# Two layer norms applied on the scalar engine, and their statistics moved, in a graph attention plus GRU kernel

## The chip, the cores and the metric

The kernel runs on one core of a Trainium2 chip. The number that is compared is the device time of one execution in microseconds (us), and beside it stands the profile of one execution. Five engines work in their own instruction streams and meet only at semaphores: TensorE (PE, with its weight loads as PEld), VectorE (DVE), ScalarE (ACT), GpSimd (POOL) and SyncE (SP, which here only issues transfers).

## The reference

For each of 8 graphs with 1024 nodes and 128 features:

```python
h = jnp.maximum(_layernorm(x, axis=-1), 0.0)
x = x + _L0_gnn_ref(h, adj, L0_gnn_W, L0_gnn_a)
h = jnp.maximum(_layernorm(x, axis=-1), 0.0)
x = x + _L1_gnn_ref(h, adj, L1_gnn_weight, w_ih, w_hh, b_ih, b_hh)
return x
```

`_L0_gnn_ref` is an attention layer: scores `leaky_relu(e_i + e_j)` where `adj > 0`, a softmax over each row of 1024, the product with `h @ W`, and an ELU. `_L1_gnn_ref` is a GRU over the graph: three times `m = h @ weight[l]`, `aggr = A.T @ m`, and a GRU cell with the gates r, z and n. `_layernorm` is `(x - mean) / sqrt(var + 1e-5)` over the 128 features of a node.

## The kernel before

All is written out by hand: each engine has one list of instructions in a fixed order with explicit semaphores, so an instruction that waits holds back all that stands behind it on its engine. A graph ("batch") is a tile of 128 partitions x 8 blocks of nodes (`T = 8`, `TH = 4` blocks are a half) x 128 features.

The program is software-pipelined. `first()` sets up weights and runs the attention of batch 0. Then `body(b, ...)` runs eight times. It holds the three GRU layers of batch b, the attention of batch a = b + 1 between them (`attend`), and the first layer norm and score vectors of batch b + 2 (`prepare`, in bodies 0 to 5 only). Both halves (c = 0, 1) of each layer have their own steps.

- First layer norm of b + 2: `norm1` on DVE takes the statistics of the 8 blocks (`bn_stats`, `bn_aggr`), `rstd1` on POOL raises variance + eps to the power of -0.5, `norm1_apply` on DVE writes `h_nat = (x - mean) * rstd` block by block, `relu_h` on ACT takes its relu in one instruction. `dots_of` on POOL multiplies it with the two attention vectors, `sums_of_dots` on DVE adds up each row. A transfer through memory spreads one of the results over all partitions.
- Attention of a: `leaky_tile` (ACT), `away_tile`, `edge_tile`, `scores` (DVE: masks and row maximum), `exp_tile` (ACT), `probT_tile` (PE transposes, ACT copies), `agg_half` (PE, 8 matmuls into one bank, L928), `aggT_half` (ACT copy), `att_half` (PE, then DVE scales by 1/sum, L662, and takes the minimum with 0, L666), `elu_exp` (ACT), `x1_half` (DVE: max + exp, then - 1 + x, then statistics of the second norm).
- Second layer norm: `rstd2_half` (POOL), `norm2_apply` (DVE, L692, 4 blocks), `norm2_split` (DVE: a rounded high part and a low part, with the relu as a maximum), `h0T_half` (PE transposes, ACT copies with relu), `split_h` (POOL).
- GRU layer l of b: `neighbours` (PE, L966), `g_hi_half` (ACT), `g_lo_half` (DVE), `hn_of_h`, `rz_of_h`, `gates_g` (PE), `hnb_half`, `r_gate`, `z_gate` (ACT), `n_input` (DVE), `n_gate` (ACT), `z_times_h` (POOL), `new_h` (DVE, the new hidden state `hkT`), `h_back` (PE transposes), `hi_half` (ACT), `lo_half` (DVE).

The PSUM banks `ps_x0` and `ps_x1` are taken in turn by the pieces of the attention (`JOBS`). `bank_free` makes PE wait until the piece before the last has been read. So the second transposes of `probT_tile(a, 4)` wait for `aggT_half(a, 0)`, and the first of `probT_tile(a, 6)` for DVE's reading in `att_half(a, 0)`. In the same way `h_back(b, 1, 0)` writes the bank `ps_hn` and waits for `hnb_half(b, 1, 1)` on ACT.

Of the kernel before, what the change touches and what calls it, by code (L numbers as in the profile page):

```python
# [13 lines left out]
P = 128  # L14
# [8 lines left out]
def gat_gru_kernel(nc, x, adj, gat_w, gat_a, layer_w, w_ih, w_hh, b_ih, b_hh, out):  # L23
# [16 lines left out]
    with ExitStack() as ctx:  # L40
# [58 lines left out]
        xn2 = sb("xn2", [TH, F])  # L99
# [27 lines left out]
        stats_done, mv_done, vare_done = sem("stats_done"), sem("mv_done"), sem("vare_done")  # L127
        rstd_done, xn_done, h_done = sem("rstd_done"), sem("xn_done"), sem("h_done")
# [137 lines left out]
        def _(pool):  # L266
# [19 lines left out]

            def dots_of(b, par, k):
# [3 lines left out]
                if isinstance(b, int) and b == 0:  # L291
# [3 lines left out]
                pool.tensor_tensor(dots[k][:], h_nat[par][:], w_rep[:, k:k + 1, :].broadcast_to([P, T, F]), ALU.mult  # L295
                                   ).then_inc(dots_done, 1)

            def z_times_h(b, l, c):
# [59 lines left out]
        def _(act):  # L358
            def relu_h(b, par):

                act.wait_ge(xn_done, b + 1)
                act.activation(h_nat[par][:], h_nat[par][:], ACT.Relu).then_inc(h_done, 1)  # L362

            def row_of_ej(b, par):

                act.wait_ge(ej_ps, b + 1)
                if not (isinstance(b, int) and b == 0):
# [71 lines left out]
            def first():  # L439
                relu_h(0, 0)  # L440
                row_of_ej(0, 0)
                leaky_tile(0, 0, 0, True)
                for t in range(T):
# [5 lines left out]
                    if t == 2:  # L449
                        relu_h(1, 1)  # L450
# [5 lines left out]
                aggT_half(0, 0, 1, True)  # L456
# [708 lines left out]
```

## Time and profile before

| | |
|---|---|
| time, 3 runs | 748.39, 748.84 (median), 749.45 us |
| profiled execution | 749.25 us, its span 747.4 us |
| mean granted TensorE clock | 0.953 of full |
| busy, share of the span | PE 85%, PEld 64%, DVE 82%, ACT 55%, POOL 40% |
| chain that ended last | PE 59%, DVE 28%, ACT 5%, issue 3%, POOL 2%, DMA 1% |

The span runs from the first to the last instruction, and 1.85 us lie around it. The engines' busy shares are means over the whole; the chain says which engine's work the end followed from.

### The profile page before, as it was taken

What the parts mean: (1) busy time and instruction counts of PE and PEld (TensorE: products, weight loads), DVE (VectorE), ACT (ScalarE), POOL (GpSimd) and SP (SyncE); (2) the same over time, 40 slices, a digit from 0 to 9 for tenths busy, and PEclk for the clock granted to TensorE, in tenths of its full rate; (3) what the DMA queues carried; (4) which work ended last, traced back from release to release, by engine and by line L of the source; (5) the groups of instructions that cost most, each with busy time, mean ns of one, the idle gap of its engine ahead of it and who ended that gap; (6) DMA issues with size and microseconds to landing.
All of it is one profiled execution on the core that took longest, in us unless ns stands there. A gap on an engine that the chain in (4) does not pass through costs nothing.

```text
span 747.4 us, 8525 instructions
## 1 busy us (share of the span) xinstructions
PE 633.5 (85%) x2845; PEld 474.9 (64%) x2845; DVE 614.5 (82%) x1122; ACT 412.9 (55%) x657; POOL 296.3 (40%) x263
## 2 busy tenths in 40 slices
PE   2497998969987899869998699896998789997896
PEld 1276766657665776558775576665766577666675
DVE  6888988989799797997889978898979979668544
ACT  1583866437753476446754476643775347643443
POOL 3132436435164153542453433643516415225442
PEclk9999999979999799989999799997999979999999
DMA  6431220123301231003301132012330112000000
GB/s 204 141 113 57 85 96 17 57 57 94 105 2 56 84 113 58 28 29 113 113 29 49 43 106 91 23 57 57 93 105 3 55 57 85 1 1 26 4 1 28
DMA packets 28667, 47.38 MB, mean 63 GB/s; under 512 B 1672, under 2 KB 19408, under 8 KB 28624
## 3 DMA queue, kind: packets, MB, share of 16 engines
q1 hardware_dynamic: 28624, 46.84, 19.5%
q8 instruction: 23, 0.38, 0.2%
q14 instruction: 20, 0.16, 0.1%
HBM read 42.60 MB, written 4.23 MB: 63 GB/s over the span
## 4 chain that ended last, share of the span: by engine, by line
PE 59%; DVE 28%; ACT 5%; issue 3%; POOL 2%; DMA 1%; SPq 0%; DVEq 0%; ACTq 0%
PE ps_g L966 14%; PE ps_x L928 13%; PE ps_x L909 6%; DVE score L650 3%; DVE aggT L666 3%; DVE h_nat L619 3%; PE ps_r L975 2%; PE ps_r L977 2%; PE ps_r L976 2%; PE ps_z L976 2%; PE ps_z L975 2%; PE ps_z L977 2%; DVE nn L727 2%; DVE att L662 2%; ACT score L384 2%
## 5 line engine op out<-in xcount | busy, mean ns | idle before, releaser
L966 PE MATMUL ps_g<-edges,h_hi 128*128 128x512 f32 x384 | 162.5, 423 | 11.2 <-DVE h_lo L736 6.6
L966 PE MATMUL ps_g<-edges,h_lo 128*128 128x512 f32 x384 | 157.2, 409 | 0.0
L303 POOL TENSOR_SCALAR tz<-tz 128x512 f32<-128x512 f32 x48 | 31.3, 653 | 209.1 <-ACT tz L425 208.5
L384 ACT ACTIVATE score<-score,nmax 128x1024 f32<-128x1024 f32 x64 | 73.7, 1151 | 58.2 <-DVE nmax L650 57.2
L928 PE MATMUL ps_x<-probT,h_nat 128*128 128x512 f32 x224 | 98.9, 594 | 2.6 <-ACT probT L391 2.6
L966 PEld LDWEIGHTS ps_g<-edges,h_hi 128*128 128x128 f32 x384 | 76.8, 200 | 31.4 <-DVE h_lo L736 10.2
L650 DVE CUSTOM_DVE_ANT_0 score<-score,away 128x1024 f32<-128x1024 f32 x64 | 89.9, 1405 | 6.4 <-ACT score L378 5.5
L909 PE MATMUL ps_x<-ident,score 128*128 128x128 f32 x512 | 71.2, 281 | 28.3 <-DVE att L662 16.8
L909 PEld LDWEIGHTS ps_x<-ident,score 128*128 128x128 f32 x512 | 60.5, 145 | 42.7 <-issue 19.9
L966 PEld LDWEIGHTS ps_g<-edges,h_lo 128*128 128x128 f32 x384 | 76.2, 199 | 15.7
L391 ACT ACTIVATE probT<-ps_x 128x512 f32<-128x512 f32 x128 | 70.8, 593 | 23.7 <-PE ps_x L909 23.6
L378 ACT ACTIVATE score<-ej,ei 128x1024 f32<-128x1024 f32 x64 | 73.1, 1145 | 5.7 <-DMA ej<-ej_kept_at 5.7
L928 PEld LDWEIGHTS ps_x<-probT,h_nat 128*128 128x128 f32 x224 | 41.9, 190 | 52.9 <-issue 46.9
L635 DVE TENSOR_SCALAR away<-adj_in 128x1024 bf16<-128x1024 int32 x64 | 64.1, 1001 | 0.0
L711 DVE TENSOR_TENSOR g_lo<-ps_g,g_hi 128x512 fp32r<-128x512 f32 x48 | 32.2, 684 | 34.4 <-ACT g_hi L411 34.4
L641 DVE TENSOR_SCALAR edges<-adj_in 128x1024 fp32r<-128x1024 int32 x64 | 60.4, 953 | 0.0
L318 POOL TENSOR_TENSOR hT_lo<-hkT,hT_hi 128x512 fp32r<-128x512 f32 x32 | 56.8, 1774 | 2.7
L909 PE MATMUL ps_hn<-ident,hkT 128*128 128x128 f32 x96 | 17.5, 314 | 45.8 <-DVE hkT L730 45.8
L295 POOL TENSOR_TENSOR dots<-h_nat,w_rep 128x1024 f32<-128x1024 f32 x16 | 39.8, 2506 | 41.3 <-ACT h_nat L362 41.3
L727 DVE SCALAR_TENSOR_TENSOR nn<-tz,nn 128x512 f32<-128x512 f32 x48 | 41.0, 854 | 16.9 <-ACT nn L431 16.9
L431 ACT ACTIVATE nn<-tr,vec 128x512 f32<-128x512 f32 x48 | 34.7, 723 | 35.7 <-DVE tr L720 35.7
L717 DVE SCALAR_TENSOR_TENSOR tr<-tr,hnb 128x512 f32<-128x512 f32 x48 | 40.6, 845 | 15.4 <-ACT tr L421 15.4
(134 smaller groups left out, 1342.9 us busy)
## 6 DMA issues: line engine op xcount, KB each, us to landing
adj_in<-in_adj SPq DMA_DIRECT2D x64, 512.0 KB, 3.3
x_nat<-in_x SPq DMA_DIRECT2D x8, 512.0 KB, 4.3
ej<-ej_kept_at SPq DMA_DIRECT2D x8, 512.0 KB, 3.5
out<-nn SPq DMA_DIRECT2D x16, 256.0 KB, 2.4
probT<-in_L_gnn_weight SPq DMA_DIRECT2D x1, 192.0 KB
probT<-in_L_gnn_w_ih SPq DMA_DIRECT2D x1, 192.0 KB
probT<-in_L_gnn_w_hh SPq DMA_DIRECT2D x1, 192.0 KB
ej_kept_at<-ej_row SPq DMA_DIRECT2D x8, 4.0 KB
```

Of the source, the lines that this page charges most:

```text
L318: pool.tensor_tensor(hT_lo[:, cols(c)], h[:, cols(c)], hT_hi[:, cols(c)], ALU.subtract).then_inc(hT_lo_done, 1)
L378: act.activation(score[t % U][:], ej[:], ACT.Prelu, bias=ei[par][:, t:t + 1], alpha=SLOPE).then_inc(leaky_done, 1)
L384: act.activation(score[t % U][:], score[t % U][:], ACT.Exp, bias=nmax[:, t:t + 1], scale=-1.0, accum_out=rowsum[:, t:t + 1]).then_inc(exp_ ...
L391: act.activation(probT[:, k * TH:(k + 1) * TH, tile_cols(t % TH)], bank_of("probT", 2 * t + k, par)[:].rearrange("p (j i) -> p j i", j=TH) ...
L635: dve.tensor_scalar(away[t % 2][:], adj_in[t % TA][:], 0.0, -K, ALU.is_le, ALU.mult).then_inc(away_done, 1)
L641: dve.tensor_scalar(edges[par][:, t, :], adj_in[t % TA][:], 0.0, None, ALU.not_equal).then_inc(edges_done, 1)
L650: dve.tensor_tensor_reduce(u[:], u[:], away[t % 2][:], -1.0, FLT_BIG, ALU.add, ALU.min, nmax[:, t:t + 1]).then_inc(max_done, 1)
L717: dve.scalar_tensor_tensor(pre[c][:], tr[c][:], 1.0, hnb[c][:], ALU.add, ALU.mult).then_inc(rh_done, 1)
L727: dve.scalar_tensor_tensor(nn[c][:], tz[c][:], 1.0, nn[c][:], ALU.subtract, ALU.mult).then_inc(zn_done, 1)
L909: last = pe.transpose(dst[:, tile_cols(t)], src, ident[:])
L928: last = pe.matmul(bank_of("agg", c, par)[:], h_nat[par][:, j, :], probT[:, j, :], start=(j == 0), stop=(j == T - 1))
L966: last = pe.matmul(ps_g[c][:], part[:, s, :], edges[par][:, s, cols(c)], start=(s == 0 and part is h_hi), stop=(s == T - 1 and part is h_lo))
```

## The change

On DVE, `norm1_apply` and `norm2_apply` are gone, and so are the relu on ACT and the minimum with 0 of the ELU. ACT writes both normalized tensors itself, a block of 128 columns at a time, as `Relu(scale * x + bias)` with scale = rstd and bias = shift, two columns with one value per partition. POOL works out `shift = -mean * rstd` with two more small instructions in each `rstd`. `norm1(b + 2)` on DVE moves from layer 1 to layer 0 (ahead of `scores(a, 4)`), `rstd1` with it, and `h_tiles` on ACT stands in layer 1 ahead of `aggT_half(a, 0)`. The ELU is written as max(v, 0) - 1 + min(exp(v), 1) with v - 1 kept, so that DVE has two passes. The products stay on POOL under another name. Cut to its core:

```diff
-            def rstd_of(dst, var, k, got, n, added, done):
-                wait_apart(pool, (got, n))
-                pool.tensor_scalar(dst, var, LN_EPS, 1.0, ALU.add, ALU.mult).then_inc(added, 1)
+            def rstd_of(dst, minus, mean_var, k, n, added, powered, done):
+                pool.tensor_scalar(dst, mean_var[:, :, 1], LN_EPS, 1.0, ALU.add, ALU.mult).then_inc(added, 1)
+                pool.tensor_scalar(minus, mean_var[:, :, 0], -1.0, 0.0, ALU.mult, ALU.add)
                 pool.wait_ge(added, n)
-                pool.tensor_tensor(dst, dst, minus_half[:, 0:k], ALU.pow).then_inc(done, 1)
+                pool.tensor_tensor(dst, dst, minus_half[:, 0:k], ALU.pow).then_inc(powered, 1)
+                pool.wait_ge(powered, n)
+                pool.tensor_tensor(minus, minus, dst, ALU.mult).then_inc(done, 1)
...
-            def relu_h(b, par):
-                act.wait_ge(xn_done, b + 1)
-                act.activation(h_nat[par][:], h_nat[par][:], ACT.Relu).then_inc(h_done, 1)
+            def h_tiles(b, par):
+                act.wait_ge(rstd_done, b + 1)
+                if b > 1:
+                    act.wait_ge(agg_ps, b * 2 - 2)
+                for t in range(T):
+                    last = act.activation(h_nat[par][:, t, :], x_nat[par][:, t, :], ACT.Relu, bias=shift[:, t:t + 1],
+                                          scale=rstd[:, t:t + 1])
+                last.then_inc(h_done, 1)
+            def h0_half(b, par, c):
+                n = b * 2 + c + 1
+                act.wait_ge(rstd2_done, n)
+                if n > 1:
+                    act.wait_ge(h0T_ps, n - 1)
+                    act.wait_ge(h0_lo_done, n - 1)
+                for t in range(TH):
+                    last = act.activation(h0[:, t, :], x1[par][:, c * TH + t, :], ACT.Relu, bias=shift2[:, t:t + 1],
+                                          scale=rstd2[:, t:t + 1])
+                last.then_inc(h0_done, 1)
...
-                act.wait_ge(attmin_done, b * 2 + c + 1)
-                act.activation(att_e[:], att_e[:], ACT.Exp).then_inc(atte_done, 1)
+                act.wait_ge(att_done, b * 2 + c + 1)
+                act.activation(att_e[:], att[:], ACT.Exp, bias=1.0).then_inc(atte_done, 1)
...
-                                             rinv[:, c * TH + t:c * TH + t + 1], None, ALU.mult)
+                                             rinv[:, c * TH + t:c * TH + t + 1], -1.0, ALU.mult, ALU.add)
-                dve.tensor_scalar(att_e[:], att[:], 0.0, None, ALU.min).then_inc(attmin_done, 1)
...
-                dve.scalar_tensor_tensor(att[:], att[:], 0.0, att_e[:], ALU.max, ALU.add).then_inc(elu_done, 1)
+                dve.scalar_tensor_tensor(x1[par][:, ts, :], att_e[:], 1.0, x_nat[par][:, ts, :], ALU.min,
+                                         ALU.add).then_inc(elu_done, 1)
                 dve.wait_ge(elu_done, n)
-                dve.scalar_tensor_tensor(x1[par][:, ts, :], att[:], -1.0, x_nat[par][:, ts, :], ALU.add,
+                dve.scalar_tensor_tensor(x1[par][:, ts, :], att[:], -1.0, x1[par][:, ts, :], ALU.max,
                                          ALU.add).then_inc(x1_done, 1)
```

Where things now stand on ACT, in layer 1 of a body (`score,rowsum` is `exp_tile`, `aggT<-ps_x` is `aggT_half(a, 0)`, `hnb` is `hnb_half(b, 1, 1)`). Before:

```order
L378 ACTIVATE score<-ej,ei 128x1024
L384 ACTIVATE score,rowsum<-score,nmax 128x1024
L399 ACTIVATE aggT<-ps_x 128x512
L416 ACTIVATE hnb<-ps_hn,b_hn 128x512
L391 ACTIVATE probT<-ps_x 128x4x128 x2
```

With the change:

```order
L399 ACTIVATE score<-ej,ei 128x1024
L405 ACTIVATE score,rowsum<-score,nmax 128x1024
L369 ACTIVATE h_nat<-x_nat,shift,rstd 128x128 x8
L420 ACTIVATE aggT<-ps_x 128x512
L437 ACTIVATE hnb<-ps_hn,b_hn 128x512
L412 ACTIVATE probT<-ps_x 128x4x128 x2
```

The eight blocks of `h_nat` have come in ahead of `aggT` and `hnb`; `relu_h` (L362) stood in layer 2 before.

The second place is DVE between layers 0 and 1 (`ISA score,nmax` is `scores(a, 4)`, behind it `g_lo_half` of layer 1). Before:

```order
L635 TENSOR_SCALAR away<-adj_in 128x1024
L641 TENSOR_SCALAR edges<-adj_in 128x1024
L650 ISA score,nmax<-score,away 128x1024
L650 ISA nmax 128x1
L711 TENSOR_TENSOR g_lo<-ps_g,g_hi 128x512 x2
```

With the change:

```order
L652 TENSOR_SCALAR away<-adj_in 128x1024
L658 TENSOR_SCALAR edges<-adj_in 128x1024
L632 BN_STATS stats<-x_nat 128x6 x8
L638 BN_AGGR mv<-stats 128x2 x8
L668 ISA score,nmax<-score,away 128x1024
L668 ISA nmax 128x1
L719 TENSOR_TENSOR g_lo<-ps_g,g_hi 128x512 x2
```

The 16 statistics instructions have moved up by three tiles of the attention, ahead of `scores(a, 4)` and `g_lo`.

The third place is ACT in layer 2, from the last `g_hi` on (`h<-` is `h0_half`, the rest as above). Before:

```order
L411 ACTIVATE g_hi<-ps_g 128x512
L399 ACTIVATE aggT<-ps_x 128x512
L369 ACTIVATE ej_row<-ps_x 8x128
L407 ACTIVATE h0T<-ps_x 128x512
L421 ACTIVATE tr<-ps_r,b_rz 128x512
L403 ACTIVATE aggT<-aggT 128x512
L425 ACTIVATE tz<-ps_z,b_rz 128x512
```

With the change:

```order
L432 ACTIVATE g_hi<-ps_g 128x512
L381 ACTIVATE h<-x_0,shift,rstd 128x128 x4
L420 ACTIVATE aggT<-ps_x 128x512
L390 ACTIVATE ej_row<-ps_x 8x128
L424 ACTIVATE aggT<-att 128x512
L428 ACTIVATE h0T<-ps_x 128x512
L442 ACTIVATE tr<-ps_r,b_rz 128x512
L446 ACTIVATE tz<-ps_z,b_rz 128x512
```

Four blocks of `h0` have come in ahead of `aggT_half(a, 1)`, and the exponential of the ELU (`aggT<-aggT`, now `aggT<-att`) now stands ahead of `h0T_half` and `r_gate`. The second `h0_half` stands behind `z_gate(b, 2, 1)` and ahead of the last `n_gate`. On DVE in layer 2, `sums_of_dots` (now `dots`) stands ahead of `x1_half(a, 0)` instead of behind it, and `x1_half(a, 1)` ahead of `n_input(b, 2, 0)` instead of behind it.

## Rows read from the trace of the kernel before

**Rows 1.** The page, part 1: busy us, share of the span, instructions.

```profile
PE 633.5 (85%) x2845; PEld 474.9 (64%) x2845; DVE 614.5 (82%) x1122; ACT 412.9 (55%) x657; POOL 296.3 (40%) x263
```

**Rows 2.** Waits of PE: line, waited for; total us, times, longest.

```profile
PE ps_hn L909 <- DVE hkT L730: 45.8, 7, 7.1
PE ps_x L909 <- DVE att L662: 16.8, 6, 2.8
```

**Rows 3.** Timeline of POOL, `rstd1` of bodies 2 and 3: start, us, engine, instruction, idle before.

```profile
291.46 0.20 POOL L277 TENSOR_SCALAR rstd<-mv 128x8 f32<-128x8 f32 x1 [5.94 <-DVE mv L610]
...
380.23 0.20 POOL L277 TENSOR_SCALAR rstd<-mv 128x8 f32<-128x8 f32 x1 [5.94 <-DVE mv L610]
```

**Rows 4.** Timeline of PE, body 2 (start, us, instruction, idle before).

```profile
292.37 0.60 PE L909 MATMUL ps_hn<-ident,hkT 128*128 128x128 f32 x4
...
306.59 1.06 PE L909 MATMUL ps_x<-ident,score 128*128 128x128 f32 x8 [2.80 <-DVE att L662]
...
319.25 1.05 PE L949 MATMUL ps_x<-w,aggT 128*128 128x128 f32 x8
...
334.12 1.12 PE L909 MATMUL ps_hn<-ident,hkT 128*128 128x128 f32 x4 [7.08 <-DVE hkT L730]
...
335.88 1.06 PE L909 MATMUL ps_r<-ident,hkT 128*128 128x128 f32 x4
```

**Rows 5.** Groups of instructions by form: count, busy us, mean ns, idle before.

```profile
L391 ACT ACTIVATE probT<-ps_x 128x512 f32<-128x512 f32 x128 | 70.8, 593 | 23.7 <-PE ps_x L909 23.6
L425 ACT ACTIVATE tz<-ps_z,b_rz 128x512 f32<-128x512 f32 x48 | 33.1, 689 | 0.2
L403 ACT ACTIVATE aggT<-aggT 128x512 f32<-128x512 f32 x16 | 10.1, 633 | 7.0 <-DVE aggT L666 7.0
L362 ACT ACTIVATE h_nat<-h_nat 128x1024 f32<-128x1024 f32 x8 | 8.4, 1055 | 12.7 <-DVE h_nat L619 12.7
L666 DVE TENSOR_SCALAR aggT<-att 128x512 f32<-128x512 f32 x16 | 22.5, 1404 | 0.5
L692 DVE TENSOR_SCALAR xn<-x,mv,rstd 128x128 f32<-128x128 f32 x64 | 27.2, 489 | 5.9 <-POOL rstd L279 5.9
L675 DVE SCALAR_TENSOR_TENSOR x<-att,x_nat 128x512 f32<-128x512 f32 x16 | 11.1, 692 | 0.5
L279 POOL TENSOR_TENSOR rstd<-rstd,minus_half 128x4 f32<-128x4 f32 x16 | 16.2, 1011 | 1.3
```

**Rows 6.** Timeline of DVE, body 2.

```profile
277.22 1.21 DVE L650 CUSTOM_DVE_ANT_0 score<-score,away 128x1024 f32<-128x1024 f32 x1
...
289.05 1.64 DVE L606 BATCH_NORM_STATS2 stats<-x_nat 128x6 f32<-128x128 f32 x8
...
293.75 0.69 DVE L736 TENSOR_TENSOR h_lo<-ps_hn,h_hi 128x512 fp32r<-128x512 f32 x1 [2.38 <-ACT h_hi L436]
...
302.10 3.10 DVE L619 TENSOR_SCALAR h_nat<-x_nat,mv,rstd 128x128 f32<-128x128 f32 x8
```

**Rows 7.** Timeline of ACT, layer 1 of body 2.

```profile
289.17 1.15 ACT L384 ACTIVATE score<-score,nmax 128x1024 f32<-128x1024 f32 x1 [2.94 <-DVE nmax L650]
...
290.32 0.57 ACT L399 ACTIVATE aggT<-ps_x 128x512 f32<-128x512 f32 x1
290.80 0.68 ACT L416 ACTIVATE hnb<-ps_hn,b_hn 128x512 f32<-128x512 f32 x1
```

**Rows 8.** Timeline of POOL, the products of body 2.

```profile
306.36 4.91 POOL L295 TENSOR_TENSOR dots<-h_nat,w_rep 128x1024 f32<-128x1024 f32 x2 [3.05 <-ACT h_nat L362]
```

**Rows 9.** Timeline of PE, the end of body 6 (one without `prepare`).

```profile
685.78 0.66 PE L909 MATMUL ps_hn<-ident,hkT 128*128 128x128 f32 x4 [3.35 <-DVE hkT L730]
```

**Rows 10.** Windows: stretch, length, busy by engine, granted clock (PEclk), DMA share, GB/s.

```profile
307.00:309.00 2.00, 2.00 (x16) 1.78 (x15) 2.00 (x2) 1.09 (x2) 2.00 (x2) 1.00 0.00 0
...
334.00:339.50 5.50, 5.38 (x19) 4.80 (x20) 5.43 (x9) 1.64 (x2) 2.21 (x2) 0.51 0.16 48
...
688.00:690.00 2.00, 1.82 (x4) 1.49 (x5) 1.32 (x3) 0.00 (x0) 1.88 (x2) 0.50 0.14 42
```

More of the change, by code:

```diff
@@ L74, in gat_gru_kernel @@
         rstd = sb("rstd", [T])
+        shift = sb("shift", [T])
         h_nat = [sb(f"h_nat{i}", [T, F]) for i in range(2)]
-        dots = [sb(f"dots{k}", [T, F]) for k in range(2)]
+        dot = [sb(f"dot{k}", [T, F]) for k in range(2)]
         ei = [sb(f"ei{i}", [T]) for i in range(2)]
@@ L340, in body @@
                     split_h(b, l + 1, 1)
+                    if prepare and l == 0:
+                        rstd1(b + 2)
                 if prepare:
-                    dots_of(b + 2, par, 1)
-                    dots_of(b + 2, par, 0)
+                    products(b + 2, par, 1)
+                    products(b + 2, par, 0)
                 if attend:
@@ L439, in first @@
             def first():
-                relu_h(0, 0)
+                h_tiles(0, 0)
                 row_of_ej(0, 0)
@@ L449, in first @@
                     if t == 2:
-                        relu_h(1, 1)
+                        h_tiles(1, 1)
                     if t == TH + 2:
@@ L514, in body @@
                     exp_tile(a, 6)
+                if prepare:
+                    h_tiles(b + 2, par)
+                if attend:
                     aggT_half(a, a_par, 0)
@@ L533, in body @@
                 hnb_half(b, 2, 0)
-                if prepare:
-                    relu_h(b + 2, par)
                 if attend:
@@ L541, in body @@
                 if attend:
+                    h0_half(a, a_par, 0)
                     aggT_half(a, a_par, 1)
@@ L554, in body @@
                 z_gate(b, 2, 1)
+                if attend:
+                    h0_half(a, a_par, 1)
                 n_gate(b, 2, 1)
@@ L611, in norm1, with dots @@
                 last.then_inc(mv_done, 1)
-            def norm1_apply(b, par, first=False):
-                dve.wait_ge(rstd_done, b + 1)
-                if not first:
-                    dve.wait_ge(agg_ps, b * 2 - 2)
-                for t in range(T):
-                    last = dve.tensor_scalar(h_nat[par][:, t, :], x_nat[par][:, t, :], mv[:, t, 0:1], rstd[:, t:t + 1],
-                                             ALU.subtract, ALU.mult)
-                last.then_inc(xn_done, 1)
-            def sums_of_dots(b, par):
-                dve.wait_ge(dots_done, b * 2 + 1)
-                if not (isinstance(b, int) and b == 0):
-                    dve.wait_ge(ej_ps, b)
-                dve.tensor_reduce(ej_col[:], dots[1][:], AxisListType.X, ALU.add).then_inc(e_done, 1)
-                dve.wait_ge(dots_done, b * 2 + 2)
-                dve.tensor_reduce(ei[par][:], dots[0][:], AxisListType.X, ALU.add).then_inc(e_done, 1)
+            def dots(b, par):
+                for n, (k, dst) in enumerate(((1, ej_col), (0, ei[par]))):
+                    dve.wait_ge(dots_done, b * 2 + n + 1)
+                    if n == 0 and b > 0:
+                        dve.wait_ge(ej_ps, b)
+                    dve.tensor_reduce(dst[:], dot[k][:], AxisListType.X, ALU.add).then_inc(e_done, 1)
             def away_tile(b, par, t):
@@ L802, in body @@
                     edge_tile(a, a_par, 4)
+                if prepare:
+                    norm1(b + 2, par)
+                if attend:
                     scores(a, 4)
@@ L815, in body @@
                     scores(a, 6)
-                if prepare:
-                    norm1(b + 2, par)
                 if attend:
@@ L954, in h0T_half @@
                 bank_free("h0T", c, b)
-                pe.wait_ge(xn2_done, b * 2 + c + 1)
-                transposes(bank_of("h0T", c, par), [xn2[:, t, :] for t in range(TH)], h0T_ps)
+                pe.wait_ge(h0_done, b * 2 + c + 1)
+                transposes(bank_of("h0T", c, par), [h0[:, t, :] for t in range(TH)], h0T_ps)
             def neighbours(b, par, l, k, c, tiles=range(TH)):
```

118 lines of the change are left out of this document (55 added, 63 removed).

## The prediction

> **What bounds the kernel now.** I read the busy shares first: PE 85% and DVE 82%, with ACT at 55% and POOL at 40% [rows 1]. No engine is full, so the order of the four lists decides. The waits of PE come next. Its largest are for DVE: 45.8 us in 7 waits at the end of a body, where the last hidden state `hkT` is late, and 16.8 us in 6 waits, one in each body with `prepare`, where PE can't reuse a bank before DVE has read the attention result (L662) [rows 2]. The two `rstd1` of bodies 2 and 3 are 88.8 us apart [rows 3]: this is the period, and six bodies repeat it. The timelines of one period show both waits: 2.80 us before 306.59 and 7.08 us before 334.12 [rows 4]. The first ends with DVE's path `scores(a, 7)` - `norm1_apply`, 3.10 us from 302.10 [rows 6] - L662.
>
> So the change aims at the right engine. What decides is what it puts in the way elsewhere: ACT is in order, and both new steps stand ahead of copies that PE waits for.
>
> **Price of a block on ACT.** No row shows an ACT instruction of 128 columns with a scale and a bias column, so I build it. The copy of 512 columns takes 593 ns, the tanh of 512 with a bias column 689 [rows 5]: a column operand costs 96 ns. Without one, 512 columns take 633 and 1024 take 1055 [rows 5]: 0.82 ns a column, so 128 columns take 633 - 384 x 0.82 = 317 ns. I price the scale column like the bias column: 317 + 192 = 510 ns. Instructions in a row overlap by some 0.1 us (aggT starts at 290.32 and lasts 0.57, hnb starts at 290.80 [rows 7]), so a block costs 0.40 us, `h_tiles` 3.2 us and an `h0_half` 1.6 to 1.7 us. The bounds: with a free scale column 0.30 a block (2.4 and 1.2 us), with no overlap 0.51 (4.1 and 2.0 us). I take the middle value because the operand is of the same kind as the one measured.
>
> ScalarE: Activation LUTs in the Trainium skill (What ACT_TABLE_LOAD costs) gives 186 ns + 0.833 ns a column, 93 ns more for each pointer operand, and an overlap of 93 ns. The bias part agrees with this trace (96 ns); the scale part no row here shows. By that page a block is an estimated 479 - 93 = 386 ns, and the sum comes out as mine within 1 us. Its rules for kernel authors speak against the change: relu, add and multiply belong on VectorE.
>
> **Layer 1: lost on ACT and DVE, before anything is won.** `norm1` costs DVE 2.3 us (from 289.05 to 291.37, where the idle 2.38 before 293.75 begins [rows 6]). Before, that work was nearly free: DVE was waiting for ACT right behind it. Now it stands ahead of `scores(a, 4)` at 277.22 [rows 6], where DVE has no idle time up to there, so `scores(a, 4)` is 2.2 us late. Queued behind it on DVE are both `g_lo` of layer 1, `scores(a, 5)` and `scores(a, 6)`. On ACT everything from `exp_tile(a, 4)` follows 2.2 us later, and `exp_tile(a, 6)`, before at 289.17 [rows 7], ends its wait for DVE at 291.4. Then come the 3.2 us of `h_tiles`, whose own input (`rstd1` on POOL) is ready long before. So `aggT_half(a, 0)` and `hnb_half(b, 1, 1)`, before at 290.32 and 290.80, start at 295.7 and 296.2: 5.4 us late.
>
> Who waits: PE. The second transposes of `probT_tile(a, 4)` need the first and `h_back(b, 1, 0)`, before at 292.37 [rows 4], needs the second. `hnb` ended at 291.48, so 0.9 us of slack are taken off: `h_back` starts at 296.9, 4.5 us late. `gates_g(b, 1, 1)`, the gates on ACT, `new_h(b, 1, 1)` and `scores(a, 7)` all follow at + 4.5.
>
> **Given back.** DVE no longer has the 3.1 us of `norm1_apply` between `scores(a, 7)` and L662: L662 is at + 1.5, and the PE work of 306.59 at 308.2, + 1.6, with its wait of 2.80 gone because PE itself is late. L666 (mean 1404 ns, stretched by POOL: the same work alone is far shorter) goes too, but the time behind it was ACT's, so the second aggregation starts at + 1.35.
>
> **Layer 2, first half.** POOL's products can't start earlier although `h_nat` is ready: they stand behind `split_h(b, 2, 1)`, which needs the late `hkT`. They started at 306.36 and took 4.91 us [rows 8]; now 308 to 312.7. DVE waits for them, since the sums now stand ahead of `x1_half(a, 0)`: 1.1 us for the second sum, 0.6 for `g_lo`, 1.4 for two passes of 692 ns [rows 5] and 1.2 for the statistics of half a batch make 317.1. POOL's `rstd2` has two small instructions more, 0.2 us and a semaphore each, beside the power's 1011 ns [rows 5]: 1.9 instead of 1.3 us and some 0.3 of port wait. `h0_half(a, 0)` runs from 319.3 to 321.0, and `aggT_half(a, 1)` is behind it, although its aggregation is done at 319.1. PE's `att_half(a, 1)`, before at 319.25 [rows 4], starts at 321.6: + 2.35.
>
> **Layer 2, second half: the gain.** Before, from 319.25 to the last `h_back` at 335.88 were 16.6 us [rows 4]. DVE now drops L666 and the four blocks of L692 (64 of them cost 27.2 us [rows 5]). But it runs through ACT more often: L662 done 2.3 us after the start; exponential 0.65; two passes with POOL in between 1.8; statistics 1.3; `n_input(b, 2, 0)` 1.4; on ACT `n_gate`, `hnb`, r, z, each 0.6 to 0.7 like the 689 of [rows 5], 2.6; then 0.7 until POOL has `rstd2`; `h0_half(a, 1)` 1.7; the last `n_gate` 0.6; `new_h` twice in part, 2.1: together 15.2. So 1.4 us are won, and the body ends at + 2.35 - 1.4 = **+ 1.0 us** (0.3 to 1.6 by how POOL and DVE share). The clock changes little: PE's 5.5 us from 334 ran at 0.51 [rows 10], and a wait of 5 us instead of 7 is still longer than the 3.35 of [rows 9], after which 688 to 690 was at 0.50 [rows 10], 1.2 GHz.
>
> **The ends.** Start: the relu goes through POOL and ACT before DVE's row sums, but DVE no longer stands 2.1 us in `norm1_apply`, some 1.4 won; `h_tiles(1, 1)` takes 2.2 us more of ACT where ACT is the bound, and the last half norm is 0.5 to 1 late: together an estimated + 1. Body 6 has neither `norm1` nor `h_tiles`: the tail's gain counts alone, - 1.0, and without the wait of 3.35 us the clock is kept, worth another 0.8: - 1.8. Body 7 is unchanged.
>
> **Sum.** 6 x 1.0 + 1 - 1.8 = + 5 us on the profiled execution's span of 747.4, which is 752.4; its own time was 749.25, 0.4 above the median of 748.84. Predicted: **754 us**, + 0.7%. What a measurement here can tell from no change is about 0.2%, 1.5 us.
>
> **Rivals.**
> 1. *The lists wait as said, slower*: 749.5 to 759. Chance 0.50.
> 2. *The blocks are cheap, faster.* If the scale column is free, a block costs 0.30: 0.8 less in `h_tiles` and 0.4 in each `h0_half`, all of it on the path, 1.6 a body. + 1.0 becomes - 0.6, the start and body 6 give - 2.5: 749.25 - 3.6 - 2.5 = 743. It decides from about 0.34 us a block downwards. For it: DVE loses some 9 us of work a body, and the second wait of PE, the largest, is the one that it ends. Against: the 96 ns of the bias column. Chance 0.25.
> 3. *The clock falls in the middle of the body.* PE now waits 2.8 us for `aggT` and, after four transposes, again for `hnb`. A wait of 2.80 left 307 to 309 at 1.00, one of 3.35 led to 0.50 [rows 9, 10]. If the clock falls to 1.2 GHz here, some 3 us of matmuls take twice as long for 1.5 us of work: 6 x 1.5 = 9 us more, 763. Chance 0.10. It also happens with blocks of 0.51, where `h_tiles` is 0.9 longer.
> 4. *It balances*: DVE's port waits and ACT's delays cancel within 0.2%, 747.3 to 750.3. Chance 0.15.
>
> The range reaches from rival 2 to rival 3: 743 to 763; the first case alone is 749.5 to 759. Faster by over 0.2%: 0.27 (rival 2 and a little of 4's edge). Same: 0.15. Slower: 0.58.
>
> **What would show it.** Right: a block of `h_nat` on ACT lasts about 0.50 and they start 0.40 apart; `aggT_half(a, 0)` comes 5 us later in its period, PE waits there for ACT some 2.8 us in six bodies, and the 2.80 for L662 is gone; in layer 2 PE waits about 1 us for `aggT_half(a, 1)` behind `h0_half(a, 0)`; the wait for `hkT` shrinks from 7.1 to some 5 us; the period is 89.8. Wrong: blocks 0.30 apart; or `norm1` in layer 0 delays nothing because DVE had caught up; or the tail from `att_half(a, 1)` to the last `h_back` is well under 15 us, since I priced POOL against DVE and that is the least certain term.

## The result and the profile after

The changed kernel took 754.93 us (median of 4 runs, 754.46 to 755.19) against 748.69 for the kernel before in the same comparison: ratio 1.0081, 95% interval 1.0064 to 1.0099, slower by 0.8%. In a second comparison (the last experiment) the same kernel took 752.33 us (9 runs, 748.51 to 756.38) against 749.13: ratio 1.0042, interval 1.0020 to 1.0064. So the change costs 0.4 to 0.8%, and the spread between its own runs is a part of the finding. One run of experiment 9 (835.54 us at a mean granted clock of 0.751, where its other nine lie between 745.76 and 751.39) is left out of its range and ratio.

The page of the changed kernel, busy time and the chain that ended last:

```profile
span 752.7 us, 8600 instructions
...
PE 641.6 (85%) x2845; PEld 472.7 (63%) x2845; DVE 532.2 (71%) x978; ACT 451.2 (60%) x777; POOL 327.7 (44%) x311
...
PE 39%; DVE 21%; POOL 15%; ACT 14%; issue 8%; DMA 1%; SPq 0%; DVEq 0%; POOLq 0%; ACTq 0%
```

Beside [rows 1], DVE lost 82 us of work, ACT and POOL gained 38 and 31, and the span grew by 5.3. Work that leaves an engine is no gain by itself. The waits of PE (line, waited for; total us, times, longest) say where it went:

```profile
PE ps_hn L910 <- DVE hkT L738: 29.0, 7, 4.7
PE ps_x L910 <- ACT aggT L420: 15.1, 6, 2.5
...
PE ps_x L950 <- ACT aggT L420: 4.9, 6, 0.9
```

Beside [rows 2]: the wait for L662 is gone (16.8 us), that for `hkT` is 16.8 us shorter, and nearly all of the 20.0 us of waiting for `aggT` is new. These three together are 13.6 us less, and yet the kernel is slower, for two reasons. The three are not all of PE's idle time: span less busy time is 113.9 us before and 111.1 after, only 2.8 less, because waits for the exponential, for `g_lo`, for `tr` and for `h` grew or came in. And the same 2845 matmuls are shown busy for 8.1 us more (641.6 against 633.5), some of it at the lower clock. A wait also shrinks when PE itself is late, as the one for L662 did, and then nothing is won.

One period on ACT, body 2 (start, us, instruction, idle before):

```profile
297.21 1.15 ACT L405 ACTIVATE score<-score,nmax 128x1024 f32<-128x1024 f32 x1 [2.94 <-DVE nmax L668]
...
298.36 3.17 ACT L369 ACTIVATE h_nat<-x_nat,shift,rstd 128x128 f32<-128x128 f32 x8
301.44 0.57 ACT L420 ACTIVATE aggT<-ps_x 128x512 f32<-128x512 f32 x1
301.92 0.67 ACT L437 ACTIVATE hnb<-ps_hn,b_hn 128x512 f32<-128x512 f32 x1
...
326.10 1.65 ACT L381 ACTIVATE h<-x,shift,rstd 128x128 f32<-128x128 f32 x4 [5.39 <-POOL shift L276]
327.65 0.57 ACT L420 ACTIVATE aggT<-ps_x 128x512 f32<-128x512 f32 x1
```

The eight blocks of `h_tiles` stand between the exponential and the copy that PE waits for, behind an idle time of 2.94 us in which they could have run. The group of the `h0_half` blocks by form (count, busy us, mean ns):

```profile
L381 ACT ACTIVATE h<-x,shift,rstd 128x128 f32<-128x128 f32 x64 | 26.3, 482 | 45.4 <-POOL shift L276 45.4
```

PE in the same body, the new wait and a matmul behind it:

```profile
302.07 0.66 PE L910 MATMUL ps_x<-ident,score 128*128 128x128 f32 x4 [2.52 <-ACT aggT L420]
...
305.38 0.63 PE L976 MATMUL ps_in<-g_hi,cT_hi 128*128 128x512 f32 x1
```

The last row lasts 0.63 us where matmuls of this form take 0.40 elsewhere. The windows of 3 us at this place in the six bodies with `prepare` (stretch, length, busy by engine, granted clock before the DMA share) show why:

```profile
123.27:126.27 3.00, 3.00 (x12) 2.58 (x11) 0.69 (x1) 2.03 (x4) 0.00 (x0) 0.52 0.00 0
212.30:215.30 3.00, 2.21 (x13) 1.83 (x14) 0.23 (x1) 2.94 (x7) 0.00 (x0) 1.00 0.02 5
302.77:305.77 3.00, 3.00 (x11) 2.46 (x12) 1.39 (x2) 2.09 (x5) 0.00 (x0) 0.64 0.03 5
392.28:395.28 3.00, 2.21 (x13) 1.83 (x14) 0.23 (x1) 2.94 (x7) 0.00 (x0) 1.00 0.00 0
481.67:484.67 3.00, 2.20 (x13) 1.82 (x14) 0.21 (x1) 2.94 (x7) 0.00 (x0) 1.00 0.00 0
570.79:573.79 3.00, 2.21 (x13) 1.83 (x14) 0.22 (x1) 2.94 (x7) 0.00 (x0) 1.00 0.00 0
```

In bodies 0 and 2 the granted clock fell towards 0.50 (1.2 GHz) behind the wait for `aggT`; in the other four, with the same wait, it stayed at 1.00 (2.4 GHz).

**Where the 5.3 us of span are.** I divide the traces where PE gets `hkT` at the end of each body (the row of PE in `ps_hn` behind its wait for `hkT`) and subtract. Starts in us:

```
end of body             0       1       2       3       4       5       6      end
before             156.57  245.38  334.12  422.88  511.63  600.35  685.78   747.4
changed            162.72  251.86  341.90  431.85  521.27  610.37  693.65   752.7
changed, 2nd trace 159.02  248.28  338.33  428.37  517.80  606.89  690.16   749.2
```

- Start and body 0: + 6.15 (second trace + 2.45).
- Bodies 1 to 5: + 3.87 together (+ 4.09). Bodies 1, 4 and 5 took 89.1 to 89.4 instead of 88.8; bodies 2 and 3, the body of a fall and the one behind it, took 90.04 and 89.95.
- Body 6, and from there to the end: - 2.15 and - 2.57 (- 2.16 and - 2.58).

**Lists and clock, taken apart.** Bodies 1 to 6 begin at the lower clock, and how long it stays there differs. The windows from 4 to 6 us behind the beginning of a body, body 4 of the kernel before (its other bodies read 0.69 too), then bodies 1 to 5 of the changed one:

```profile
426.88:428.88 2.00, 2.00 (x8) 1.58 (x7) 2.00 (x2) 0.00 (x0) 0.99 (x1) 0.69 0.68 192
...
166.72:168.72 2.00, 2.00 (x10) 1.62 (x9) 2.00 (x2) 0.00 (x0) 0.99 (x1) 0.91 0.70 193
255.86:257.86 2.00, 2.00 (x10) 1.64 (x9) 2.00 (x2) 0.00 (x0) 1.00 (x1) 1.00 0.70 191
345.90:347.90 2.00, 2.00 (x6) 1.55 (x5) 2.00 (x4) 0.00 (x0) 0.98 (x1) 0.50 0.71 195
435.85:437.85 2.00, 2.00 (x9) 1.60 (x8) 2.00 (x4) 0.00 (x0) 0.98 (x1) 0.78 0.70 192
525.27:527.27 2.00, 2.00 (x10) 1.65 (x9) 2.00 (x2) 0.00 (x0) 0.99 (x1) 0.95 0.71 195
```

DVE's last `edges` ahead of the moved statistics, 31 us into the body and ahead of all that the change moved there, shows what this is worth: in bodies 1 to 5 it starts 0.56 and 0.65 us earlier, 0.30 later, 0.25 and 0.56 earlier than in the kernel before, counted from the body's beginning, in the order of these clocks. Less this offset, the bodies cost + 0.89, + 1.95, + 0.89, + 0.92 and + 0.94 us. So the lists cost 0.9 us in a body, the fall in the middle of body 2 another 1.05, and the clock at the beginnings gives 1.7 back in all.

### The profile page after: what moved, and what is told of

It is laid out like the page before. It is cut to its first block, busy times and chain, and to the rows that moved or that the text cites. A ratio compares the mean times of both kernels' runs of the same rounds, so it can differ in the third digit from the quotient of the medians.

```text
span 752.7 us, 8600 instructions
## 1 busy us (share of the span) xinstructions
PE 641.6 (85%) x2845; PEld 472.7 (63%) x2845; DVE 532.2 (71%) x978; ACT 451.2 (60%) x777; POOL 327.7 (44%) x311
## 4 chain that ended last, share of the span: by engine, by line
PE 39%; DVE 21%; POOL 15%; ACT 14%; issue 8%; DMA 1%; SPq 0%; DVEq 0%; POOLq 0%; ACTq 0%
PE ps_g L967 11%; PE ps_x L910 5%; POOL dot L299 3%; ACT h_nat L369 3%; PE ps_x L929 3%; DVE hkT L738 3%; DVE nn L735 3%; POOL hT_lo L322 3%; POOL zh L309 3%; DVE away L652 2%; DVE score L668 2%; ACT score L405 2%; PE ps_hn L910 2%; POOL hT_hi L319 2%; POOL rstd L274 2%
## 5 line engine op out<-in xcount | busy, mean ns | idle before, releaser
L967 PE MATMUL ps_g<-edges,h_hi 128*128 128x512 f32 x384 | 160.6, 418 | 8.9 <-DVE h_lo L744 6.6
L967 PE MATMUL ps_g<-edges,h_lo 128*128 128x512 f32 x384 | 154.8, 403 | 0.0
L307 POOL TENSOR_SCALAR tz<-tz 128x512 f32<-128x512 f32 x48 | 29.7, 618 | 224.4 <-ACT tz L446 224.4
L910 PE MATMUL ps_x<-ident,score 128*128 128x128 f32 x512 | 73.8, 285 | 29.5 <-ACT aggT L420 15.1
L725 DVE SCALAR_TENSOR_TENSOR tr<-tr,hnb 128x512 f32<-128x512 f32 x48 | 35.7, 743 | 30.8 <-ACT tr L442 30.6
L381 ACT ACTIVATE h<-x,shift,rstd 128x128 f32<-128x128 f32 x64 | 26.3, 482 | 45.4 <-POOL shift L276 45.4
L658 DVE TENSOR_SCALAR edges<-adj_in 128x1024 fp32r<-128x1024 int32 x64 | 50.8, 803 | 0.0
L271 POOL TENSOR_SCALAR rstd<-mv 128x4 f32<-128x4 f32 (+1 forms) x24 | 12.4, 518 | 87.1 <-DVE mv L702 51.0
```

The costliest lines, as they stand in the source:

```text
L658: dve.tensor_scalar(edges[par][:, t, :], adj_in[t % TA][:], 0.0, None, ALU.not_equal).then_inc(edges_done, 1)
L725: dve.scalar_tensor_tensor(pre[c][:], tr[c][:], 1.0, hnb[c][:], ALU.add, ALU.mult).then_inc(rh_done, 1)
L910: last = pe.transpose(dst[:, tile_cols(t)], src, ident[:])
L967: last = pe.matmul(ps_g[c][:], part[:, s, :], edges[par][:, s, cols(c)], start=(s == 0 and part is h_hi), stop=(s == T - 1 and part is h_lo))
```

## The experiments

In each comparison the kernel before ran beside: 748.55, 749.75 and 749.13 us. A period is the mean distance of the powers in `rstd1`: 88.8 before, 89.8 in the changed kernel.

**1. The price of a block.** The scale column is left out of both ACT norms, so the multiplication by `rstd` isn't done.

```diff
-  last = act.activation(h_nat[par][:, t, :], x_nat[par][:, t, :], ACT.Relu, bias=shift[:, t:t + 1],
-                        scale=rstd[:, t:t + 1])
+  last = act.activation(h_nat[par][:, t, :], x_nat[par][:, t, :], ACT.Relu, bias=shift[:, t:t + 1])
```

> The changed kernel, but both norms on ACT leave out the multiplication by rstd (the scale column; the output differs by it), all instructions and waits else as they are. First theory, that the cost lies in the length of the blocks at the places where PE waits behind ACT: a block starts 0.30 instead of 0.40 us after the one before, h_tiles lasts 2.4 instead of 3.2 us, an h0_half 1.2 instead of 1.65, and a body loses 1.6 us of path and its fall of the clock in the middle: 743 to 746 us. Rival, that the statistics moved ahead of scores(a, 4) are the loss: the blocks matter little and it stays at 752 to 755.

745.69 us (744.87 to 746.59), ratio 0.9956 (0.9941 to 0.9971). Its row on ACT and its wait on PE:

```profile
291.96 2.43 ACT L369 ACTIVATE h_nat<-x_nat,shift 128x128 f32<-128x128 f32 x8
...
PE ps_x L908 <- ACT aggT L418: 10.7, 6, 1.8
```

Eight blocks take 0.74 us less, 0.09 a block, so the scale column costs what the bias column does. The wait for `aggT` shrinks by 0.73, just that. The period is 88.7, the clock falls in the middle of none of the six bodies, and the kernel is faster than before. Rival 2 of the prediction had its direction right and its size nearly (743 forecast, on 1.6 us a body where the period lost 1.1), but its premise was false.

**2. The blocks where ACT idles.**

```diff
+ if prepare:
+     h_tiles(b + 2, par)
+ if attend:
      exp_tile(a, 6)
- if prepare:
-     h_tiles(b + 2, par)
- if attend:
      aggT_half(a, a_par, 0)
```

> The changed kernel with one swap on ACT: the eight blocks of h_nat ahead of exp_tile(a, 6) instead of behind it. There ACT idles 2.94 us for DVE. First theory, that the blocks cost because of what stands behind them: they fit the idle time, aggT_half(a, 0) comes 3 us earlier, PE's wait of 2.5 us for it and the fall of the clock vanish, and the period shortens by 2 to 4 us: 733 to 743 us. Rival, that the blocks cost what they last wherever they stand: 752 to 755.

732.24 us (729.79 to 734.25), ratio 0.9775 (0.9750 to 0.9800). ACT in body 2:

```profile
287.50 3.19 ACT L369 ACTIVATE h_nat<-x_nat,shift,rstd 128x128 f32<-128x128 f32 x8
290.57 1.15 ACT L405 ACTIVATE score<-score,nmax 128x1024 f32<-128x1024 f32 x1
...
291.71 0.59 ACT L420 ACTIVATE aggT<-ps_x 128x512 f32<-128x512 f32 x1
```

The idle 2.94 us before the exponential is filled, PE's wait of 2.5 us for this `aggT` is gone, and the period is 86.2. Against the changed kernel, and counted as above, body 4 is 3.0 us shorter by its lists and another 1.0 by the clock at its beginning. The same 3.2 us of work cost 20 us of time more or less, by the place of one call.

**3. The statistics moved alone.** The kernel before, with `norm1` and `rstd1` at their new places and everything else as before.

```diff
@@ DVE, layer 1
+ if prepare:
+     norm1(b + 2, par)
  if attend:
      scores(a, 4)
@@ POOL
-     if prepare and l == 1:
-         rstd1(b + 2)
...
+     if prepare and l == 0:
+         rstd1(b + 2)
```

> The kernel before with only the statistics of batch b + 2 (norm1 on DVE) and rstd1 on POOL moved to layer 0; norms applied on DVE as before. First theory: scores(a, 4) to scores(a, 6) and exp_tile(a, 6) are 2.2 us late, 0.9 us of slack are taken off, a body is 1.4 us longer: 755 to 759 us. Rival, that DVE's idle time behind it absorbs the 2.2 us: 747 to 750.

760.28 us (759.81 to 762.62), ratio 1.0157 (1.0138 to 1.0175): + 11.7 us, above the expected 6 to 10. PE's large waits and two windows of body 1, then the same two of body 2:

```profile
PE ps_hn L910 <- DVE hkT L730: 45.9, 7, 7.1
PE ps_x L910 <- DVE att L662: 16.8, 6, 2.8
...
222.17:225.17 3.00, 2.58 (x12) 2.23 (x13) 2.97 (x4) 1.39 (x4) 2.81 (x2) 0.70 0.00 0
225.17:228.17 3.00, 3.00 (x14) 2.49 (x13) 3.00 (x3) 1.84 (x4) 2.09 (x1) 0.73 0.00 0
312.54:315.54 3.00, 2.42 (x18) 2.23 (x19) 2.97 (x4) 1.36 (x3) 2.65 (x2) 1.00 0.00 0
315.54:318.54 3.00, 2.58 (x12) 1.53 (x10) 3.00 (x4) 2.09 (x4) 2.25 (x1) 1.00 0.00 0
```

Both old waits are as long as in [rows 2]; everything in between is late. The period is 90.8, 2.0 longer, but that mean joins two kinds of body. In bodies 0, 1, 3 and 5 the clock fell for some 5 us near the end of layer 1, where it had not before; bodies 1, 3 and 5 took 91.6 to 91.7 us. Bodies 2 and 4 took 89.5 and 89.3: no fall, and the clock was back about 1 us of work sooner at their beginning. By the order of the lists alone the row of PE behind the wait for L662 is 1.6 to 1.9 us late in either kind (body 1: + 1.86; body 2: + 0.75, where it had been 1.03 ahead), against 1.4 expected; the fall of body 1 adds 1.05. So the 2.2 us of `norm1` come through almost whole, and the clock decides in which bodies they show.

**4. The two-pass ELU alone**, on the kernel before: the minimum on DVE goes, two passes are left behind the exponential as before, and the rest of the change is left out.

```diff
- dve.tensor_scalar(att_e[:], att[:], 0.0, None, ALU.min).then_inc(attmin_done, 1)
...
+ dve.scalar_tensor_tensor(x1[par][:, ts, :], att_e[:], 1.0, x_nat[par][:, ts, :], ALU.min, ALU.add)
```

> The kernel before with only the ELU in two passes (the minimum with 0 on DVE gone, the exponential taken from v - 1 with bias 1). First theory: the minimum of the second half, 0.78 us, is on the path to the last hidden state, that of the first half hides behind the port waits for POOL's products: 0 to 0.8 us a body less, 744 to 749 us. Rival, that both minima (2.55 and 0.78 us) are on the path: 735 to 740 us.

747.02 us (744.77 to 749.59, 10 runs), ratio 0.9980 (0.9962 to 0.9998). The group of DVE's first pass behind the exponential in the kernel before, then the first and the second in this one:

```profile
L673 DVE SCALAR_TENSOR_TENSOR att<-att,aggT 128x512 f32<-128x512 f32 x16 | 18.5, 1159 | 0.8 <-ACT aggT L403 0.8
...
L671 DVE SCALAR_TENSOR_TENSOR x<-aggT,x_nat 128x512 f32<-128x512 f32 x16 | 32.7, 2046 | 1.1 <-ACT aggT L403 1.1
...
L674 DVE SCALAR_TENSOR_TENSOR x<-att,x 128x512 f32<-128x512 f32 x16 | 11.1, 692 | 0.5
```

Two passes of the same form take 2046 and 692 ns. In body 2 the first lasts 2.87 us beside POOL's products in the first half, as L666 had lasted 2.55 there against 0.78 in the second half. The 22.5 us of L666 left, and 14.2 came back in the pass that took its place (18.5 before, 32.7 now); DVE's busy time fell by 8.4 us and the kernel's by 1.5.

**5. The second `aggT` ahead of `h0_half`.**

```diff
+ aggT_half(a, a_par, 1)
  h0_half(a, a_par, 0)
- aggT_half(a, a_par, 1)
```

> The changed kernel with one exchange on ACT: aggT(a,1) stands ahead of h0_half(a,0) instead of behind it. In the changed kernel PE waits 4.9 us in six bodies (0.8 each) in ps_x for aggT, behind the 1.65 us of h0_half, which itself had waited 5.4 us for the second norm's shift. First theory: the wait for the second aggT is a small cost of its own, on top of the h_tiles; it goes, h0_half starts at most 0.6 us later, and a body gets 0.3 to 0.8 us shorter: 750 to 753 us. Rival, that the second layer norm's chain decides and this wait is hidden behind it: no change, 754 to 756.

755.76 us (753.94 to 758.69), ratio 1.0090 (1.0061 to 1.0119), with the median inside what the changed kernel itself shows: the rival was right. PE's 0.8 us for this copy go, and in body 4 `att_half(a, 1)` is 1.2 us earlier. But 4 us behind it PE now waits 0.66 us for `tr`, and from there on all but 0.27 us of the gain is lost; 0.24 of these 0.27 us are the clock at the body's beginning. So the chain of the second norm, not this copy, decides there.

**6. `x1_half` ahead of the sums.**

```diff
- if prepare:
-     dots(b + 2, par)
  g_lo_half(b, 2, 0)
  if attend:
      x1_half(a, a_par, 0)
+ if prepare:
+     dots(b + 2, par)
```

> The changed kernel with one exchange on DVE: x1_half(a,0) with its statistics stands ahead of the two sums of the score products (dots). In the changed kernel the two sums wait 1.06 and 1.17 us in each body for POOL's products, and x1, rstd2 and h0_half stand behind them. First theory: h0_half is up to 2.2 us less late, of which about 0.9 reaches the wait for aggT(a,1), so a body gets 0.5 to 1 us shorter: 749 to 752 us. Rival, that only the h_tiles ahead of exp6 set the body's length: 754 to 756. A second rival: the sums come later, the next ej row with them, and the start of the next body's scores is late: 756 to 760.

746.41 us (745.94 to 748.24), ratio 0.9964 (0.9948 to 0.9981): 8.5 us less than the first measurement of the changed kernel, 5.9 less than the second, where 3 to 6 were expected. The rows of DVE in the changed kernel that this addresses:

```profile
317.07 1.22 DVE L647 TENSOR_REDUCE ej_col<-dot 128x8 f32<-128x1024 f32 x1 [1.06 <-POOL dot L299]
319.46 1.22 DVE L647 TENSOR_REDUCE ei<-dot 128x8 f32<-128x1024 f32 x1 [1.17 <-POOL dot L299]
...
321.19 0.68 DVE L689 SCALAR_TENSOR_TENSOR x<-aggT,x_nat 128x512 f32<-128x512 f32 x1
```

All periods are now 88.6 to 88.8, some 0.5 less than a period of the changed kernel without a fall of the clock, and the clock falls in the middle of no body. Counted as above, body 4 is 1.05 us shorter by its lists and 0.42 longer at its beginning, where the clock comes back later. So the exchange was worth the upper end of what was expected. The rest of the difference goes with the absent falls and a shorter start (157.75 us to the end of body 0, against 162.72 and 159.02). PE's wait for `aggT` in front of that place is still 2.5 us in all six:

```profile
PE ps_x L911 <- ACT aggT L420: 15.1, 6, 2.5
```

**7 and 8. Combinations.** Number 7 has the moves of 2 and 6, number 8 the move of 5 as well.

> Both moves: h_tiles ahead of exp6 on ACT, and x1_half(a,0) ahead of the two sums on DVE. With the h_tiles away from the wait, 732.2 us was measured; there POOL's products start early, so the sums wait little and the second exchange is worth less than in the changed kernel. First theory: 0 to 0.6 us a body, 728 to 732 us. Rival, that the wait for the second aggT is the next thing that sets the body in both: 0.7 to 1 us a body, 726 to 728 us.

> All three moves: h_tiles ahead of exp6, x1_half(a,0) ahead of the sums, aggT(a,1) ahead of h0_half(a,0). First theory: once h_tiles stand where ACT idles, the remaining wait for aggT(a,1) is 5.5 us in all, and taking it away gives 0.3 to 0.8 us a body against the kernel with the h_tiles moved alone: 727 to 731 us. Rival, that the second norm's chain decides: the same as with h_tiles moved alone, 731 to 733.

Number 7: 725.55 us (723.39 to 727.32), ratio 0.9682 (0.9660 to 0.9704), period 85.0. Number 8: 731.97 us (729.86 to 733.81), ratio 0.9768, period 86.3. So 7 beat both of its expectations and 8 missed its first one: the third move loses 6.4 us. ACT in the corresponding body, of 7 and then of 8:

```profile
308.03 1.65 ACT L381 ACTIVATE h<-x,shift,rstd 128x128 f32<-128x128 f32 x4 [4.22 <-POOL shift L276]
310.37 0.60 ACT L420 ACTIVATE aggT<-ps_x 128x512 f32<-128x512 f32 x1 [0.69 <-PE ps_x L930]
```

```profile
313.68 0.60 ACT L420 ACTIVATE aggT<-ps_x 128x512 f32<-128x512 f32 x1 [6.55 <-PE ps_x L930]
314.17 1.64 ACT L381 ACTIVATE h<-x,shift,rstd 128x128 f32<-128x128 f32 x4
```

In 8 ACT waits 6.55 us for PE with `h0_half` standing behind. Counted from the power of its body (274.87 and 278.17), `h0_half` starts at 33.2 in 7 and at 36.0 in 8. DVE's `split_h0` and all behind it follow. Where the copy's input came early (number 5) the exchange was free; where the norm's comes early it isn't.

**9 and 10. The blocks on the other side of the copy**: `h_tiles` behind `aggT_half(a, 0)` and `hnb_half(b, 1, 1)`; number 10 has the move of 6 as well.

```diff
- if prepare:
-     h_tiles(b + 2, par)
  if attend:
      aggT_half(a, a_par, 0)
  hnb_half(b, 1, 1)
+ if prepare:
+     h_tiles(b + 2, par)
```

> The changed kernel with the h_tiles moved to the other side of the wait: behind aggT(a,0) and hnb(1,1) on ACT, where the probT copy and the gates of the second half of layer 1 stand behind them. First theory (what costs is that aggT stands behind 3.2 us of h_tiles; the copy of h_nat is not needed before POOL's products, which start 12 us later): PE's waits for aggT of 15.1 us go, the probT copy is 3.2 us late instead and has about 3 us of matmuls ahead of it, so a body gets 1 to 2.5 us shorter: 739 to 749 us. Rival, that 3.2 us of ACT time cost the same at any place of this stretch, since the gates of layer 1 stand behind them too: 752 to 757 us.

> The kernel with the h_tiles behind hnb(1,1), and x1_half(a,0) ahead of the two sums on DVE. The second exchange was worth 8.5 us in the changed kernel and 6.7 us beside the h_tiles ahead of exp6. First theory: it is worth 5 to 9 us here too, since h0_half stands behind the sums whatever the h_tiles do. Rival, that with the h_tiles late, the products and so the sums bound the end of the body: 0 to 3 us.

Number 9: 748.56 us (745.76 to 751.39 in nine runs), ratio 0.9986 (0.9969 to 1.0004), at the upper edge of its first theory's range. Number 10: 747.53 us (745.19 to 751.10), ratio 0.9984 (0.9961 to 1.0006), 1.0 us from 9, so its rival was right. The waits of PE in 9:

```profile
PE ps_g L967 <- DVE h_lo L744: 20.3, 15, 2.3
...
PE ps_x L950 <- ACT aggT L420: 5.7, 7, 0.9
```

The 15.1 us for `aggT` went and 13.7 came back for `h_lo` (6.6 in the changed kernel): ACT's copy `h_hi`, the input of `h_lo`, now stands behind the blocks. On this side 3.2 us cost nearly the same, 4 to 6 us less in all, since layer 1's chain runs through ACT again right behind; of the three places tried only the one with the idle time is free.

**11. The changed kernel once more.**

> The changed kernel once more, with a second trace. The first one shows the granted clock at its lower level for some 3 us in the middle of two of six bodies. If the kernel sits at the edge where PE's wait of 2.5 us lets the clock fall or not, another trace shows another number or other bodies of it, at the same time within 1 us; if something in those two bodies does it, they are again bodies 0 and 2. The time: 754 to 756 us.

752.33 us, 748.51 to 756.38 in 9 runs. Windows at the corresponding place of its bodies 1, 2 and 3:

```profile
209.20:212.20 3.00, 2.71 (x15) 2.23 (x16) 0.69 (x1) 2.94 (x6) 0.00 (x0) 1.00 0.00 0
298.25:301.25 3.00, 2.69 (x13) 2.21 (x14) 0.69 (x1) 2.73 (x6) 0.00 (x0) 0.82 0.02 5
387.81:390.81 3.00, 2.71 (x12) 2.21 (x13) 0.44 (x1) 2.36 (x5) 0.00 (x0) 0.68 0.00 0
```

Bodies 2 and 3 this time instead of 0 and 2, so it varies from execution to execution which body falls. Body 2 is in every such pair, in the traces of experiments 5 and 10 too (bodies 2 and 5 in both); whether that is chance is open. That the time would be the same within 1 us was wrong: the spread here is 8 us in 9 runs, where the kernel before spread over 3.3 in 24. Falls in the middle need not be the whole of it: number 9, with none in its trace, spreads over 5.6 us in nine runs, and the first four runs of the changed kernel over 0.7.

## Why the prediction was right, point by point

The forecast was 754 us and slower; it came out at 754.9 and 752.3. The terms of the lists were right to 0.1 or 0.2 us; the clock, put at almost nothing, was not, and its parts cancelled.

- **Price of a block: right.** 0.51 us long was forecast and 0.48 measured; eight took 3.17 us (3.2 forecast) and an `h0_half` 1.65 (1.6 to 1.7). The price of the scale column, which no row of before showed, is 0.09 by experiment 1. The Trainium skill's page ScalarE: Activation LUTs (What ACT_TABLE_LOAD costs) leads to an estimated 386 ns from block to block; (3.17 - 0.48) / 7 = 0.384 agrees. The advice of the same page of the Trainium skill (Rules for kernel authors) that relu, add and multiply belong on VectorE held for the change as it was made, and the runs limit it: in experiments 2 and 7, with the norms on ACT where ACT idles, the kernel was 2.2 and 3.2% faster than the one before with them on DVE. Those kernels carry the rest of the change too, of which the statistics alone cost 1.6% and the ELU alone gave 0.2%.
- **Layer 1 late: right.** Body 2 begins 6.48 us later (251.86 against 245.38). From that offset and [rows 6, 7], `scores(a, 4)` at 285.28 is 1.6 us late (2.2 forecast), `exp_tile(a, 6)` at 297.21 1.6 late (2.2), `aggT_half(a, 0)` at 301.44 4.6 late (5.4). All three would seem over-priced by 0.6 to 0.8. But ahead of the statistics this body was 0.65 us early already, by the clock at its beginning; from there the three are 2.2, 2.2 and 5.3 late, as forecast. PE waits 2.52 us there (2.8), and the 2.80 for L662 are gone. Experiment 3 shows the first half of the mechanism alone and experiment 2 undoes the second.
- **Layer 2: right.** Body 4 has no fall of the clock. Its `att_half(a, 1)` on PE, in the kernel before and in the changed one:

```profile
496.77 1.05 PE L949 MATMUL ps_x<-w,aggT 128*128 128x128 f32 x8
```

```profile
507.81 1.13 PE L950 MATMUL ps_x<-w,aggT 128*128 128x128 f32 x8 [0.82 <-ACT aggT L420]
```

  With the offset of body 4 (431.85 - 422.88 = 8.97) it is 2.07 us late (2.3 without the 0.25 of the clock at the beginning), 2.35 forecast, behind a wait of 0.82 for the copy, 1 forecast. From here to `hkT` are 14.86 us before and 13.46 after: 1.40 won, 1.4 forecast, the term that the prediction called its least certain.
- **The body's sum: + 1.0 forecast, + 0.9 by the lists.** "The clock changes little" is the step that failed. It changed in both directions: at the beginning of four of bodies 1 to 5 it came back sooner and gave 0.25 to 0.65 us, in body 3 it came back later and took 0.30, and in the middle of two of the six bodies it fell, as rival 3 described, though not in six (1.05 in body 2). Bodies without a fall came out at + 0.3 to + 0.7, or + 1.2 where the clock came back late. The mean period agrees with the forecast 89.8 because these parts offset one another. Experiments 1 and 6 have no such fall and run below 747.
- **The ends: mis-sized, both.** The start was to cost + 1. The first exponential of body 0 waits for more than that: the `ej` row came 0.4 us late (the 1.4 us that DVE saves there didn't show), and the blocks took 3.17 instead of 1.04 us of an ACT that has no idle time there: + 2.4 at that point (+ 1.7 in the second trace). Behind it, a fall of the clock between 75 and 85 us (0.83 and 0.82 over its two halves, where the second trace reads 1.00) adds 1.5, the fall in the middle of body 0 1.3, and body 0's own lists the rest. In the second trace, with neither fall, start and body 0 together cost 2.45, close to the 2.0 forecast. Body 6 was to give - 1.0 and the kept clock behind it - 0.8. The body gave - 2.15, 0.7 of it by the clock at its beginning and 1.4 by its lists (the tail's gain that the prediction had itself worked out as 1.4), and the stretch to the end, forecast as unchanged, - 2.57: half of it (685.78 to 703.66 before, 693.65 to 710.22 after, 1.31) where the clock kept 1.00 after the shorter wait, the other half in body 7, where a wait of PE for `hkT` of 0.99 us is gone. What ends that wait sooner no run tests.
- **The sum.** Forecast + 5.0: start and body 0 + 2.0, bodies 1 to 5 + 5.0, ends - 1.8 (rounded). Measured + 6.15, + 3.87, - 4.72, together + 5.3; in the second trace + 2.45, + 4.09, - 4.74, together + 1.8. The direction and the 0.9 a body rest on steps that the runs confirmed. That the total agreed to 1 us in the first measurement is luck: + 2.8 us from two falls of the clock in the first 163 us were offset by more than was forecast for the ends. The second measurement, 1.7 us below the forecast, is the same kernel.

What stays open is what decides whether the clock falls after the 2.5 us wait. Experiment 6 has the same wait in all six bodies and no fall, the changed kernel two falls in either trace, and experiment 10, without the wait for `aggT`, two as well. The length of the wait alone does not tell them apart. Open in the same way is what sets how long the lower clock lasts at the beginning of a body.

## What to carry to other kernels

When work moves to an engine that has room on average, look for the row with idle time just before the new place in its list, and on which side of that wait the work lands: here 3.2 us ahead of the exponential were free, behind it they and their clock cost 20 us, and one place further still 16. Price each part alone, and then ask what it makes possible: the early statistics alone cost 11.7 us, but the fastest version (0.968 of the time before) starts its blocks ahead of the exponential, and the `rstd` of the old place (POOL's power ends at 293.4 in body 2 of the kernel before) comes behind it (289.17). No run has that order with the late statistics. And when two traces of one kernel differ by more than its runs should, compare the granted clock body by body before explaining either. Here a term looked over-priced by 0.6 us until the clock at the body's beginning was taken off.

## What the runs showed of the hardware

- The granted clock behind the same wait of PE (2.5 us) fell in 2 of 6 like bodies, in bodies 0 and 2 in one trace and in 2 and 3 in the next. This kernel spread over 8 us in 9 runs.
- The stretch at 1.2 GHz across the ends of bodies 0 to 5 varies in length. Behind the fall in body 2 of the first trace it reached about 2 us further into body 3 (0.50 from 345.90 to 347.90, where bodies 1, 4 and 5 read 0.78 to 0.95), which took 89.95 us though its own clock hadn't fallen in the middle. Behind the fall in body 0, and behind those of the second trace, it didn't.
- POOL's power of 128x8 took 1.65 us at the start and 2.15 in every body, with DVE busy beside it, and the small instruction ahead of it 0.20 and 1.08. In experiment 3, at the same place, the power took 1.71; what stretches it to 2.15 is not shown:

```profile
285.45 1.08 POOL L271 TENSOR_SCALAR rstd<-mv 128x8 f32<-128x8 f32 x1 [4.62 <-DVE mv L638]
...
286.77 2.15 POOL L274 TENSOR_TENSOR rstd<-rstd,minus_half 128x8 f32<-128x8 f32 x1
```
